# A bank operand for the maxima's split, and routing's group comparisons on GpSimd

### What does this kernel compute?

```python
# attention, per head (x is layer-normed)
scores = where(causal, q @ k.T * scale, min)
y = softmax(scores) @ v                  # then @ wo
# routing
sc = sigmoid(x @ gate_weight.T) + gate_bias
group_scores = top_k(sc.reshape(T, 4, 8), 2)[0].sum(-1)
_, gidx = top_k(group_scores, 2)         # the two best of 4 groups
masked = where(emask > 0, sc, -inf)      # emask: experts of these groups
_, topidx = top_k(masked, 6)
# experts
eo = (silu(x @ w_gate) * (x @ w_up)) @ w_down
out = routed + shared + 0.1 * anchor
```

### Which lines change?

The low part of the maxima takes its left operand from a PSUM bank. For that, the first reduction writes into a bank that the split now claims (and does so for the blocks with one key chunk too, which took it straight from the maxima before); the transposes write into the same bank. The wait for a bank's last user moves from TensorE's program to a function that any engine can call. Routing's step 3, two comparisons on VectorE, becomes a difference and two comparisons with zero on GpSimd. Two costs and the rank of the first chunk's routing change in the scheduler.

```diff
-ROUTE = (("POOL", 90), ("DVE", 120), ("POOL", 25), ("DVE", 60), ("POOL", 65), ("DVE", 25), ("POOL", 145), ("DVE", 50), ("DVE", 90), ("DVE", 90),
+ROUTE = (("POOL", 90), ("DVE", 120), ("POOL", 25), ("POOL", 95), ("POOL", 65), ("DVE", 25), ("POOL", 145), ("DVE", 50), ("DVE", 90), ("DVE", 90),
...
-ROUTE_RANK = (4.5, 100, 121, 142)
+ROUTE_RANK = (5.5, 100, 121, 142)
...
-        step("DVE", ("nm_split", n), 45, n + 1, *[("max", *ev[1:]) for ev in steps], n >= 1 and ("shift", n - 1))
-        step("PE", ("shift", n), 60, n + 1, ("nm_split", n), bank=1, until=("shift_copy", n))
+        step("DVE", ("nm_split", n), 55, n + 1, *[("max", *ev[1:]) for ev in steps], n >= 1 and ("shift", n - 1), bank=1, until=("shift_copy", n))
+        step("PE", ("shift", n), 60, n + 1, ("nm_split", n))
...
+                    elif r == 3:
+                        other = gscore[:].unsqueeze(2).to_broadcast([P, TPC, EG, EG])
+                        own = gscore[:].unsqueeze(3).to_broadcast([P, TPC, EG, EG])
+                        link(nc.gpsimd.tensor_tensor(above[:], other, own, ALU.subtract))
+                        link(nc.gpsimd.tensor_scalar(ties[:], above[:], 0.0, None, ALU.is_equal))
+                        last = nc.gpsimd.tensor_scalar(above[:], above[:], 0.0, None, ALU.is_gt)
...
-                    left = heard[:, :, :, 0]
-                    if BLOCKS[n][1]:
-                        left = nmax[:]
-                        nc.vector.tensor_reduce(left, heard, AX.X, ALU.min)
+                    bank_turn(dve, ev)
+                    left = bank(ev)[:, 0:TPC * REP].rearrange("p (i j) -> p i j", j=REP)
+                    nc.vector.tensor_reduce(left, heard, AX.X, ALU.min)
...
-                    elif r == 3:
-                        other = gscore[:].unsqueeze(2).to_broadcast([P, TPC, EG, EG])
-                        own = gscore[:].unsqueeze(3).to_broadcast([P, TPC, EG, EG])
-                        nc.vector.tensor_tensor(above[:], other, own, ALU.is_gt)
-                        last = nc.vector.tensor_tensor(ties[:], other, own, ALU.is_equal)
```

More of the change, by code:

```diff
@@ L515, in build @@
         nmax_h = sb("nmax_h", [P, 2, TPC, REP, CPB])
-        nmax = sb("nmax", [P, TPC, REP])
         nm2 = sb("nm2", [P, TPC, SHIFTS, REP], F32R)
@@ L664, in build, with bank_turn @@
         out_rows = out.rearrange("b t d -> (b t) d").rearrange("(n p) d -> p n d", p=P)
+        def bank_turn(engine, ev):
+            for user in BEFORE[ev]:
+                kind = user[0]
+                if kind == "p1":
+                    engine.wait_ge(max_ready, MAX["max", *user[1:]])
+                elif kind == "p2":
+                    engine.wait_ge(exp_ready, EXP["exp", *user[1:]])
+                elif kind in ("xT", "post_T"):
+                    engine.wait_ge(lo_ready, LO[kind + "_lo", user[1]])
+                elif kind == "kproj":
+                    engine.wait_ge(lo_ready, LO["k_lo", user[1]])
+                elif kind == "proj":
+                    engine.wait_ge(lo_ready, LO["q_lo", user[1]])
+                elif kind == "am":
+                    engine.wait_ge(lo_ready, LO["a_lo",])
+                elif kind in ("k0", "q0"):
+                    engine.wait_ge(lo_ready, LO[kind + "_lo", user[1]])
+                elif kind == "am2":
+                    engine.wait_ge(copied, COPIED["m_copy",])
+                elif kind == "vproj":
+                    engine.wait_ge(copied, COPIED["v_copy", user[1]])
+                elif kind == "nm_split":
+                    engine.wait_ge(copied, COPIED["shift_copy", user[1]])
+                elif kind == "post_logits":
+                    engine.wait_ge(copied, COPIED["post_tanh", user[1]])
+                elif kind == "post_cwT":
+                    engine.wait_ge(copied, COPIED["cwT_copy", user[1]])
+                elif kind == "cwb":
+                    engine.wait_ge(copied, COPIED["cwb_copy", *user[1:]])
+                elif kind == "post_out":
+                    engine.wait_ge(normed_ready, NORMED["post_nrm", user[1]])
+                elif kind == "fin_T":
+                    engine.wait_ge(normed_ready, NORMED["fin_nrm", user[1]])
+                elif kind == "pv":
+                    engine.wait_ge(ylat_ready, user[1] + 1)
+                elif kind == "ones":
+                    engine.wait_ge(recip_ready, user[1] + 1)
+                elif kind == "down" and user[1] < NU - MT:
+                    engine.wait_ge(copied, COPIED["fin_copy", user[1] // MT])
+                elif kind in ("warm", "hold"):
+                    continue
+                elif kind == "g":
+                    engine.wait_ge(silu_ready, SILU["silu", user[1]])
+                else:
+                    engine.wait_ge(h_lo_ready, H_LO["lo", user[1]])
@@ L975, in _ @@
                         act.wait_ge(shift_in[(n - 2) % QRING], 16 * ((n - 2) // QRING + 1))
-                    nc.scalar.activation(shift_rows[:, n % 2, :], bank(("shift", n))[0:SHIFTS * REP], ACT.Copy).then_inc(copied, 1)
+                    nc.scalar.activation(shift_rows[:, n % 2, :], bank(("nm_split", n))[0:SHIFTS * REP], ACT.Copy).then_inc(copied, 1)
                 elif kind == "exp":
@@ L1249, in _ @@
         def _(pe):
[L1250 to L1295, removed]
@@ L1316, in _ @@
                     pe.wait_ge(lo_ready, LO["xT_lo", 0])
-                    bank_turn(ev)
+                    bank_turn(pe, ev)
                     own = slice(QROWS * g, QROWS * g + QROWS)
@@ L1399, in _ @@
                     pe.wait_ge(nm2_ready, n + 1)
-                    bank_turn(ev)
                     for i in range(TPC):
-                        last = nc.tensor.transpose(bank(ev)[0:SHIFTS * REP, P * i:P * i + P], nm2[:, i].rearrange("p a j -> p (a j)").bitcast(F32), ident[:])
+                        last = nc.tensor.transpose(bank(("nm_split", n))[0:SHIFTS * REP, P * i:P * i + P], nm2[:, i].rearrange("p a j -> p (a j)").bitcast(F32), ident[:])
                     last.then_inc(misc_full, 1)
```

### What did one profiled run look like?

One profiled execution on the slowest core, in us unless ns is written; L12 is line 12 of the kernel. 1 busy time (PEld: TensorE's weight loads), 2 busy tenths in 40 slices (PEclk: granted clock), 3 DMA queues, 4 the chain that ended last, 5 costly groups with the idle time before them and its releaser, 6 DMA issues.

```text
span 405.5 us, 6914 instructions
## 1 busy us (share of the span) xinstructions
PE 385.0 (95%) x2104; PEld 257.6 (64%) x2104; DVE 289.0 (71%) x711; ACT 231.9 (57%) x450; POOL 303.7 (75%) x354
## 2 busy tenths in 40 slices
PE   8989999999999969999999999999999999999992
PEld 8664555645445625434566888778877888788871
DVE  6996998675967894545528876597765777566764
ACT  4555355664664635756574655865665655565552
POOL 6117959999799995997879887598855988376651
PEclk9999999999999998999999999999999999999996
DMA  7367370074500500500000000000000000000000
GB/s 220 52 158 126 50 200 3 0 107 146 77 5 2 79 1 4 78 4 2 2 2 0 2 2 0 2 26 1 2 0 2 26 1 2 1 0 27 0 0 26
DMA packets 9905, 14.54 MB, mean 36 GB/s; under 512 B 1232, under 2 KB 5520, under 8 KB 9488
## 3 DMA queue, kind: packets, MB, share of 16 engines
q1 hardware_dynamic: 9584, 13.49, 16.4%
q10 hardware_dynamic: 288, 0.64, 0.5%
HBM read 6.26 MB, written 1.05 MB: 18 GB/s over the span
## 4 chain that ended last, share of the span: by engine, by line
PE 72%; DVE 12%; POOL 7%; issue 4%; ACT 2%; DMA 2%; SPq 0%; POOLq 0%; DVEq 0%; ACTq 0%
PE ps L1299 9%; PE ps L1300 9%; PE ps L1301 9%; PE ps L1413 7%; PE ps L1426 7%; PE ps L1392 6%; PE ps L1495 5%; PE ps L1497 4%; PE ps L1496 4%; DVE nmax_h L1144 3%; PE ps L1436 3%; POOL probs L808 2%; DMA qst<-q_lo 2%; DVE nm L1157 2%; PE ps L1309 1%
## 5 line engine op out<-in xcount | busy, mean ns | idle before, releaser
L888 POOL TENSOR_TENSOR silu<-silu,cwb 128x512 f32<-128x512 f32 x80 | 102.5, 1292 | 36.1 <-ACT silu L1018 32.0
L808 POOL TENSOR_TENSOR probs<-probs 128x1024 f32<-128x1024 f32 (+3 forms) x64 | 106.3, 1687 | 19.7 <-ACT probs L988 10.3
L1144 DVE TENSOR_REDUCE nmax_h<-ps 128x1 f32<-128x512 f32 (+3 forms) x152 | 91.7, 655 | 30.8 <-PE ps L1395 23.7
L988 ACT ACTIVATE probs<-ps 128x512 f32<-128x512 f32 (+1 forms) x152 | 80.3, 577 | 56.6 <-PE ps L1413 38.0
L1216 DVE TENSOR_TENSOR ps<-silu,ps 128x512 f32<-128x512 f32 (+1 forms) x84 | 57.8, 694 | 33.7 <-POOL silu L888 28.7
L1223 DVE TENSOR_TENSOR h_lo<-ps,h_hi 128x512 fp32r<-128x512 f32 (+1 forms) x84 | 57.2, 686 | 22.7 <-ACT h_hi L1030 21.9
L1018 ACT ACTIVATE silu<-ps 128x512 f32<-128x512 f32 x80 | 47.8, 597 | 39.7 <-PE ps L1301 33.6
L1030 ACT ACTIVATE h_hi<-ps 128x512 fp32r<-128x512 f32 (+1 forms) x84 | 50.0, 597 | 27.2 <-DVE ps L1216 26.2
L1299 PE MATMUL ps<-xT_hi,w_hi 128*128 128x512 f32 x164 | 65.2, 397 | 0.0
L1301 PE MATMUL ps<-xT_hi,w_lo 128*128 128x512 f32 x164 | 64.5, 393 | 0.0
L1300 PE MATMUL ps<-xT_lo,w_hi 128*128 128x512 f32 x164 | 64.4, 393 | 0.0
(11 more groups left out here) (187 smaller groups left out, 516.8 us busy)
## 6 DMA issues: line engine op xcount, KB each, us to landing
qst<-q_hi SPq DMA_DIRECT2D x14, 256.0 KB, 5.6
qst<-q_lo SPq DMA_DIRECT2D x7, 256.0 KB, 6.8
x_sb<-in_attn_x SPq DMA_DIRECT2D x4, 256.0 KB, 6.5
raw<-in_ffn_w_gate SPq DMA_DIRECT2D x1, 1024.0 KB, 5.1
raw<-in_ffn_w_up SPq DMA_DIRECT2D x1, 1024.0 KB, 5.2
raw<-in_ffn_w_down SPq DMA_DIRECT2D x1, 1024.0 KB, 4.8
kst<-k_hi SPq DMA_DIRECT2D x6, 128.0 KB, 5.0
result<-x_sb SPq DMA_DIRECT2D x3, 256.0 KB, 2.3
```

The lines of the kernel that those rows point to most:

```text
L808: nc.gpsimd.tensor_tensor(into, into, probs[:, BUF[n, kt], j:end, cols], ALU.add).then_inc(added, 1)
L888: nc.gpsimd.tensor_tensor(silu[:, k % HRING, :], silu[:, k % HRING, :], cwb[:, m % 2, t // ET, :], ALU.mult).then_inc(scaled_ready, 1)
L988: nc.scalar.activation(probs[:, BUF[n, kt], j:j + w, at:at + cols], bank(full)[:, 0:w * cols].rearrange("p (w c) -> p w c", w=w), ACT.Exp) ...
L1144: nc.vector.tensor_reduce(nmax_h[:, n % 2, i, j:j + w, h], bank(full)[:, 0:w * keys].rearrange("p (w k) -> p w k", w=w), AX.X, ALU.max, ne ...
```

### How long did it take before?

| | before |
|---|---|
| median of three runs | 410.92 us (407.57 to 411.22) |
| the profiled execution | 407.81 us, span 405.5 us |
| TensorE busy | 385.0 us (95%) |
| VectorE, ScalarE, GpSimd busy | 289.0, 231.9, 303.7 us |
| chain that ended last | TensorE 72%, VectorE 12%, GpSimd 7% |
| mean granted TensorE clock | 0.987 |
| VectorE h_lo <- bank, h_hi, 128x512, x84 | mean 686 ns |

### What was predicted before the run?

TensorE, busy 385.0 of 405.5 us, was taken as the bound. Gains of 6.8 us, less about 1 us for routing and half a microsecond for the bank, gave a forecast of 405.5 us, range 400 to 412 us.

### Faster or slower?

New time over old: 0.993, so faster.

| | before | after |
|---|---|---|
| median of 20 executions | 409.53 us | 406.90 us |
| ratio, 95% interval | | 0.993 (0.991 to 0.995) |
| the profiled execution | 407.81 us, span 405.5 us | 405.73 us, span 403.7 us |
| chain that ended last: TensorE, VectorE, GpSimd | 72%, 12%, 7% | 76%, 6%, 7% |

The change takes 0.7% off, clear of noise and less than half of what its first part is worth alone, as the experiments show.

What follows compares the result with a forecast made beforehand.

Steps and rivals of the forecast that it cites:

- The bank operand should end this wait: Maxima's split at 146.7 us: a bank operand ends the transposes' 4.10 us wait; sum of gains 6.8 us.
- The evidence by analogy: 84 VectorE subtractions with one bank operand beside busy GpSimd average 686 ns without such an outlier, so the split's wait should end.
- Clock tail: After the split's wait TensorE ran 3.5 us at a granted clock of 0.52; ending the wait frees 1.7 us.
- Routing "has slack": Comparisons cost GpSimd some 1.2 us four times; routing has slack, but the near-full attention stage gives back about 1 us.
- The half microsecond for the bank held longer: Loss term for the split holding its bank longer: half a microsecond given back.
- The reordered lists may go either way: New costs and rank reorder every engine's list; the effect may go either way, and no size was given.
- The strongest rival: Split's bank wait or GpSimd routing delays probability additions: 6 to 10 us TensorE gap, about 415 us; 0.15 for over 1% slower.

Runs made afterwards that it cites:

- its first part: The kernel before, old order and banks, with only the split's left operand moved to the bank that its transposes use: 403.48 us, ratio 0.983.

### Why was the prediction right, and where not?

The forecast was 405.5 us in a range of 400 to 412; the time is 406.9 us. The direction and the mechanism of the gain held; one cost was mis-sized, and another, the new order, was not priced at all. That the number came so close is partly luck: 405.5 us stood for a gain of 5.4 us from a median of three of 410.9 us, while the median of 20 is 409.5 us and the gain 2.6 us, about half. The outcome given the highest chance (0.55), faster by over 1%, did not come.

- **Main cause of the outcome.** The maxima's split no longer waits behind GpSimd, and the new rank of chunk 0's routing opens a hole on TensorE that takes half of this back. With the operand changed alone, in the old order, the kernel took 403.5 us, ratio 0.983 against the kernel before; with the whole change but the old rank 403.0 us, ratio 0.985; with the whole change 406.9 us, ratio 0.993.
- **"The bank operand should end this wait", 6.8 us.** Right in mechanism and size. All eight subtractions take 174 or 175 ns where the longest took 5,424, and the operand alone was worth 1.7%, about 7 us. One reading was off: the prediction had a single GpSimd addition run from 141.0 us, but its row counts five in a row (x5), and three of them overlapped the wait. The evidence by analogy held: the 84 subtractions with one operand in a bank took 656 to 698 ns each, though in the expert stage and not beside these additions. Putting the old operand back under the new order made it 425.3 us, with subtractions of 6.96 and 5.79 us, so it is the operand that ends the wait and not the new order. The Trainium skill, page "SBUF — State Buffer", section "Who interferes with whom", states that a VectorE instruction with two SBUF inputs contends with a GpSimd instruction that reads SBUF; the traces agree with it: the same subtraction beside the same additions is short with one SBUF input and long with two.
- **Clock tail, 1.7 us of the 6.8.** It was right to count it: the 3.5 us after the wait had a granted clock of 0.52 before, and 148 to 156 us is all work at 1.00 after.
- **Routing "has slack", about 1 us given back.** Too small for the old order. Moved alone, the comparisons cost 0.6% (0.3 to 0.9%), 2 to 2.5 us. The term counted GpSimd's near-full attention stage; the trace showed the added cost in the expert stage, where VectorE waits 3.0 us longer for GpSimd's scaled tiles. Within the change the cost is not resolved: 0.985 with routing on GpSimd in the new order (old rank) and 0.983 without it in the old order have overlapping intervals. In the new order VectorE's wait for the scaled tiles is 25.7 us, below the 28.7 us of the kernel before, so the growth is not seen there. The half microsecond for the bank held longer was not measured apart.
- **"The reordered lists may go either way", no term in the sum.** This is the step that failed. The rank had a price and a sign: with the bank operand it costs 0.993 against 0.985, about 3.3 us; with the old operand 3.1%, about 12 us, partly because TensorE then waits 10.5 us for the split (6.2 us before). The hole could have been foreseen in the trace before: the transposes and logits of chunk 0, some 2 us of TensorE between 87.5 and 91.3 us, stood ahead of block 4's first score matmul and helped to cover the loads that it needs, the last of which landed at 93.3 us, 0.2 us before the matmul. The rank took these 2 us of cover away, and the last load, the low part of the keys, lands 1.2 us later as well, at 94.5 us. TensorE then idles 3.0 us and runs 4 us at a clock of 0.68.
- **The strongest rival**, a new TensorE gap with a low-clock tail for 415 us, had the right form. The gap that came is 3 us rather than 6 to 10, and it comes from loads for block 4 that nothing covers, not from the split's bank or from GpSimd.

The path by the runs: the operand alone took off 7.0 us (0.983); the whole change with the old rank took off 6.2 us (0.985), not clearly apart from the first; the rank gave 3.3 us back, which leaves 2.9 us (0.993; the medians say 2.6 us). This adds up by construction, since each step is a difference of two runs. With routing at its cost in the old order, 2.5 us, the sum would be 1.2 us of gain; the gap to 2.9 us is within the intervals of the terms.

### What carries over to other kernels?

A VectorE subtraction of 16 elements can cost 5 us if both operands lie in SBUF while GpSimd works through a row of additions; look for a maximum far above the median on small two-operand VectorE instructions, and move one operand to a bank if it has to be written anyway. When a change touches costs or ranks of a list scheduler, time it with the old rank too: here the rank that came along cost half of the gain. Before moving work away in time, ask which transfer it covered.

### What did the runs show that I had not expected?

The wait of the subtraction can outlast the GpSimd instruction that it meets. At 146.74 us in the kernel before, GpSimd was in an addition that had started at 145.71 us; two more started, at 148.04 and 150.33 us, before the subtraction ended at 152.16 us, when the row did:

```profile
148.04 2.33 POOL L808 TENSOR_TENSOR probs<-probs 128x1024 f32<-128x1024 f32 x1
...
150.33 1.79 POOL L808 TENSOR_TENSOR probs<-probs 128x768 f32<-128x768 f32 x1
```

The Trainium skill, "SBUF — State Buffer", section "SBUF: two separate sides", has the pair held for the whole instruction by whichever starts first; here the two later additions went first too, so the wait lasted longer than one instruction. At 175.06 us another subtraction waited for one addition only (1.62 us). What decides between the two was not tried.

The price of a short TensorE idle time is not fixed: 0.38 us of it before 96 us left the clock at 1.00 in the kernel with the operand changed alone, and 0.40 us at the same place was followed by some 13 us at about 0.50 in the kernel that also had routing's comparisons on GpSimd in the old order. The first of these comparisons came only at 102.3 us, after the clock had fallen. The executions of that second kernel spread from 403.8 us (mean clock 0.993) to 409.7 us (0.980). One profile is not enough to price such a gap.
